# Extra TensorE transposes of the identity before and between the first useful ones

**Trace summary.** The page is one execution under the profiler, slowest core; times in us unless marked ns, Lnnn a source line. Parts: engine busy times, 40 slices in busy tenths (PEclk is TensorE's granted clock), DMA queues, the critical chain, the costliest instruction groups (busy, mean ns, idle before and its releaser), DMA issues.

```text
span 654.6 us, 16856 instructions
## 1 busy us (share of the span) xinstructions
PE 621.0 (95%) x4860; PEld 523.6 (80%) x4860; DVE 476.9 (73%) x2319; ACT 499.1 (76%) x1613; POOL 307.8 (47%) x350
## 2 busy tenths in 40 slices
PE   3878999999999999999999999999998999999997
PEld 2756788787878878888887878888677999999886
DVE  6577768757766775776776687676667988888884
ACT  3457776877786786877779678677776999999894
POOL 1242424334243343335344342545345877878774
PEclk9998999999999999999999999999999999999999
DMA  7226101001000100100010010013000100000001
GB/s 201 84 85 208 33 10 44 7 5 32 18 0 17 37 0 5 34 15 4 17 32 0 5 37 12 6 28 96 2 2 0 34 24 32 24 24 32 25 24 42
DMA packets 23601, 21.87 MB, mean 33 GB/s; under 512 B 4928, under 2 KB 22800, under 8 KB 23568
## 3 DMA queue, kind: packets, MB, share of 16 engines
q1 hardware_dynamic: 22752, 19.90, 10.2%
q10 hardware_dynamic: 816, 1.57, 0.7%
HBM read 10.23 MB, written 4.19 MB: 22 GB/s over the span
## 4 chain that ended last, share of the span: by engine, by line
PE 37%; ACT 20%; POOL 14%; issue 14%; DVE 13%; DVEq 1%; POOLq 0%; ACTq 0%
ACT probs L658 14%; POOL q L593 8%; PE ps_job L1135 7%; PE ps_job L1137 6%; PE ps_job L1136 6%; PE ps_y L1184 5%; PE ps_score L1154 4%; PE ps_pt L1165 4%; POOL probs L595 4%; DVE xn L930 3%; ACT y_hi L680 2%; POOL scale L599 2%; DVE probs L890 1%; DVE stats L914 1%; ACT pt L674 1%
## 5 line engine op out<-in xcount | busy, mean ns | idle before, releaser
L658 ACT ACTIVATE probs<-probs,neg_max 120x128 f32<-120x128 f32 (+3 forms) x544 | 206.9, 383 | 115.2 <-DVE neg_max L890 114.9
L566 POOL TENSOR_TENSOR probs<-probs,row_rec 120x512 f32<-120x512 f32 (+1 forms) x144 | 134.8, 956 | 280.0 <-DVE row_rec L901 280.0
L658 ACT ACTIVATION_READ_ACCUMULATOR probs<-probs,neg_max 120x1 f32 (+2 forms) x544 | 102.5, 188 | 0.0
L890 DVE CUSTOM_DVE_ANT_0 probs<-ps_score,mask_block 120x128 f32<-120x128 f32 (+1 forms) x416 | 92.5, 280 | 6.7 <-issue 6.6
L593 POOL TENSOR_TENSOR q<-w_raw,gain 128x1024 f32<-128x1024 f32 x32 | 77.0, 2405 | 37.3 <-ACT w_raw L723 37.3
L1184 PE MATMUL ps_y<-pt,v_all 128*64 128x240 f32 (+3 forms) x576 | 72.1, 371 | 10.8 <-ACT pt L670 6.6
L1154 PE MATMUL ps_score<-kb,q 64*120 64x128 f32 (+3 forms) x1088 | 77.8, 281 | 1.3 <-DVE neg_max L890 0.8
L1135 PE MATMUL ps_job<-wo_hi,y_hi 128*128 128x256 f32 x256 | 78.3, 306 | 0.3 <-DVE x_all L867 0.3
L1154 PEld LDWEIGHTS ps_score<-kb,q 64*120 64x120 f32 (+2 forms) x1088 | 64.4, 180 | 16.8 <-issue 9.8
L1137 PE MATMUL ps_job<-wo_hi,y_lo 128*128 128x256 f32 x256 | 72.3, 282 | 0.0
L1136 PE MATMUL ps_job<-wo_lo,y_hi 128*128 128x256 f32 x256 | 72.2, 282 | 0.0
(11 more groups left out here) (144 smaller groups left out, 1496.5 us busy)
## 6 DMA issues: line engine op xcount, KB each, us to landing
x_all<-in_L_attn_X_dram SPq DMA_DIRECT2D x8, 512.0 KB, 3.5
out_dram<-pt SPq DMA_DIRECT2D x32, 128.0 KB, 1.7
w_raw<-in_L_ffn_w_dram SPq DMA_DIRECT2D x2, 1024.0 KB, 5.9
v_all<-v_st SPq DMA_DIRECT2D x16, 112.0 KB
st_wq<-in_L_attn_Wq_dram ACTq DMA_DIRECT2D x1, 1024.0 KB, 6.8
st_wo<-in_L_attn_Wo_dram SPq DMA_DIRECT2D x4, 256.0 KB, 4.3
v_all<-v_st SPq DMA_DIRECT2D x16, 64.0 KB
v_all<-v_all SPq DMA_DIRECT2D x56, 4.0 KB
```

Source lines behind the costliest of these rows:

```text
L566: pool.tensor_tensor(p, p, row_rec[0:un.rows, un.slot, 0:2 * un.groups].unsqueeze(2) .to_broadcast([un.rows, 2 * un.groups, un.keys]), ALU ...
L658: last = act.activation(p, p, ACT.Exp, scale=-1.0, bias=neg_max[0:un.rows, un.slot, 2 * r + g:2 * r + g + 1], accum_out=row_sum[0:un.rows, ...
L890: last = dve.tensor_tensor_reduce(probs[0:un.rows, u // 2 % 3, un.slot, group, 0:un.keys], ps_score[g][0:un.rows, col:col + un.keys], mask ...
```

**Timings so far.**

- time, median of 3: 655.56 us
- profiled execution, its own time: 656.42 us
- its span in the trace: 654.6 us
- TensorE matmul busy: 621.0 us (95%)
- TensorE weight load busy: 523.6 us (80%)
- ScalarE busy: 499.1 us (76%)
- VectorE busy: 476.9 us (73%)
- mean granted TensorE clock: 0.995
- TensorE busy from 0 to 10 us: 0.45 us
- TensorE busy from 10 to 25 us: 13.26 us
- granted clock, 0 to 45 us: 1.00
- granted clock, 45 to 50 us: 0.69
- chain that ended last, by engine: PE 37%, ACT 20%, POOL 14%, issue 14%, DVE 13%

**Computes.**

```python
x = L0_attn_X                                            # (8, 512, 256)
x = x + _L0_attn_ref(_layernorm(x, axis=-1), Wq, Wk, Wv, Wo)
x = x + _L0_ffn_ref(_layernorm(x, axis=-1), ln1_g, ln1_b, w1, b1, ln2_g, ln2_b, w2, b2)

# inside _L0_attn_ref
Q = (X @ Wq).reshape(b, t, N_HEADS, d)
K = (X @ Wk).reshape(b, t, N_KV_HEADS, d)
V = (X @ Wv).reshape(b, t, N_KV_HEADS, d)
logits = jnp.einsum('bthd,bshd->bhts', Q * scale, K)
exp = jnp.exp(masked - mx) * M
P = exp / denom
Y = jnp.einsum('bhts,bshd->bthd', P, V)
return Y.reshape(b, t, N_HEADS * d) @ Wo
```

**Patch.** 36 transposes of the 128 x 128 identity are put behind the first transpose of TensorE, and 10 more behind the second X job of the phase PRE. They write 128 columns of the bank pair `ps_pt`, nothing reads them, they wait for nothing and signal nothing.

```diff
             pe.wait_ge(dist_ready, 1)
             pe.transpose(ps_score[0][:, 0:P], dist_t, ident[:, :]).then_inc(dist_mm, 1)
 
+            def keep_busy(n):
+
+                for _ in range(n):
+                    pe.transpose(ps_pt[:, 0, 0:P], ident[:, :], ident[:, :])
+
+            keep_busy(36)
+
             def split_matmul(dst, terms):
...
                         transpose_probs(b, d - 1)
                     for job in jobs_of(phase, d)[1:]:
                         job_product(phase, b, job)
+                    if phase == PRE and d == 4:
+                        keep_busy(10)
```

**After the run.** The edit hardly moved the run time (-0.42%).

The changed kernel takes 653.02 us (median of 6, 652.98 to 653.28) where the kernel before takes 655.70 us on the same chip (median of 6, 655.16 to 656.43). The ratio is 0.9958, 95% interval 0.9948 to 0.9968. Beside the experiments further down the kernel before was run again, and there its median was 656.19 us (26 executions, 655.04 to 656.47), 0.5 us above the 655.70 us of these six. The ratios of the experiments go by that set, and medians of the two sets can be compared only to about that 0.5 us.

What follows compares the result with a forecast made beforehand. TensorE was taken to set the pace in the first 25 us. Gains of 0.8 and 2.7 us less 0.3 us leave 3.2 us at the first scores, all reaching the end: 652.3 us, 8 chances in 10 for 650.6 to 654.9 us.

Steps and rivals of the forecast that it cites:

- That TensorE sets the pace up to the first scores: In the first 25 us TensorE was taken to set the pace, with waits of 6.75 us and 1.50 us.
- That transposes alone do not hold TensorE slow: Around 56 us before the change, four transposes take 1.12 us and four soon after 0.60 us.
- Eight useful transposes in 1.1 us and 0.8 us less up to the first product: If the clock has risen by 10.19 us, they take 1.1 us for 1.94 us; first projection 0.8 us earlier.
- Thirteen products with 0.2 us saved on each, 2.7 us: In the first projections, some thirteen slow products of 512 columns save 0.2 us each, 2.7 us.
- 0.3 us taken off because the 36 might end near 10.6 us: Before the useful transposes: with the last third fast the 36 end near 10.6 us, so 0.3 us is deducted.
- The 10 extra as mere filling of a free wait: Before the projections: the ten cost 1.2 us at the fast pace and fit into the wait of 1.50 us.
- The whole shift reaches the end: Behind the first scores lies a chain without slack from DMA; 3.2 us should reach the end, give or take 1 us.
- The way to the other side: At the start: all 36 run slow, useful transposes start 1.9 us late, projections stay slow, time about 657.5 us.

**Why the prediction was right.**

The main cause of the measured gain is the pace of TensorE in the first projections. Before, TensorE came out of an idle start, and thirteen products ran at 0.43 to 0.44 us, which is the level of 1.2 GHz (512 columns in 0.43 us). With the 46 extra transposes around the first useful ones they run at 0.23 us, the level of 2.4 GHz. This is worth 2.82 us of the 3.52 us by which the first scores start earlier, and the faster useful transposes bring the other 0.70 us.

- That TensorE sets the pace up to the first scores: right. The useful transposes started at 10.19 us before and at 10.20 us after, and with TensorE's pace changed in between the first scores came 3.52 us earlier.
- That transposes alone do not hold TensorE slow: right, but weakly founded. It was read from the trace before, where four transposes near 56 us took 1.12 us and four soon after 0.60 us; eight products had run just ahead of them. The 36, with only one transpose ahead of them, show it.
- Eight useful transposes in 1.1 us and 0.8 us less up to the first product: measured 1.06 us and 0.70 us.
- Thirteen products with 0.2 us saved on each, 2.7 us: measured 2.82 us.
- 0.3 us taken off because the 36 might end near 10.6 us, behind the arrival of the normed rows: this term was wrong, and what it measured is nothing: they ended near 9.4 us in the trace, 0.78 us before the rows came, and the useful transposes started at 10.20 us, as before (10.19 us). The pace rose between 7.5 and 8 us, when fewer were done than the two thirds that the estimate had kept slow, and a slow transpose was counted at 0.24 us where the starts are about 0.21 us apart (with the 10 alone the eight useful ones start at 10.20 us and the 10 at 11.93 us). With that term the forecast for the first scores was 3.2 us, and it was 3.52 us. The margin is thin all the same: in one execution with the 36 alone they ended at 10.12 us, and the useful transposes started at 10.25 us.
- The 10 extra as mere filling of a free wait: the cost was right, 1.25 us within the wait, but they were given no gain. Without them the time was 653.18 to 655.10 us, where it is 652.98 to 653.28 us with them: in the trace at 655.10 us the clock fell to 1.2 GHz some 0.1 us into the first product, in that at 653.32 us it did not, behind the same wait of 1.66 us. What differed is the work ahead: a first wait of 1.57 us in the one, none in the other. That this difference decides is argued from two traces, not shown.
- The whole shift reaches the end: right. With 66 transposes in place of 36 the useful work started 1.92 us later and the kernel took 1.88 us longer, at the same fast pace. In six different fillings of the start, eight traces in all (table below), the span is 629.4 to 629.8 us longer than the start of the first scores, which moved between 21.70 and 25.22 us. The later stretches at half clock, between 40 and 60 us, come at other times after the change, and that does not show in the span.
- The way to the other side, all 36 slow and the rows kept waiting: it did not come about. The cost it names is real: the 66 started the useful work 1.92 us late and cost as much.

| transposes at the start, in the gap | first scores, us | span, us | span less first scores |
|---|---|---|---|
| 0, 0 | 25.22 | 654.6 | 629.4 |
| 0, 0, second trace | 25.03 | 654.7 | 629.7 |
| 36, 10 | 21.70 | 651.2 | 629.5 |
| 36, 0 | 23.66 | 653.3 | 629.6 |
| 36, 0, second trace | 21.75 | 651.5 | 629.8 |
| 0, 10 | 23.22 | 652.7 | 629.5 |
| 18, 10 | 23.72 | 653.3 | 629.6 |
| 66, 10 | 23.62 | 653.1 | 629.5 |

The time came to 653.02 us for 652.3 us forecast. The medians differ by 2.7 us where the traces differ by 3.4 us. The profiled execution of before, at 656.42 us, was among its longest; others took down to 655.16 us on the same chip. In 26 further executions the kernel before had a median of 656.19 us, against which the gain would be 3.2 us; which of the two is nearer is open. What the shorter executions do otherwise is open too, as both traces of before are of the long kind. Without the wrong term of 0.3 us the sum would have given 652.06 us, further from the measured time, so part of the nearness is luck.

Another reading, that any early work wakes the engine for good, fell with 18 transposes in place of 36: the pace rose among them, they end at 6.64 us, and in the wait of 3.57 us that follows the clock fell again. The useful transposes take 1.94 us as before and the kernel 654.63 us, no less than with the 10 in the gap alone (654.48 us).

**What to carry to other kernels.**

Look at the distance between the starts of equal matmuls in the first microseconds and behind every long wait of TensorE. Where it is twice that of the steady state and TensorE sets the pace there, work that nothing reads can fill the wait, provided that it lasts up to the useful work, ends before the data is there, and also covers the short waits right behind; here 36 were enough, 18 bought nothing beside the 10, and 66 gave back 1.88 us. The filling needs some margin, as the pace rose anywhere between about 6 and 9 us with the work starting at 3.23 us each time. To know beforehand what such a gain is worth, find the first point that the rest hangs on, here the start of the first scores, and see whether anything behind it has slack.

**What the runs showed of the hardware.**

- fp32 transposes of 128 x 128 alone bring TensorE to its fast pace: from 4 to 7 per half microsecond, between 7.5 and 8 us, with nothing else on the engine. Back to back they start about 0.21 us apart at the slow pace and 0.11 us at the fast one (eight in 1.73 us and in 0.90 us up to the next start).
- The moment of the rise differs between executions with the same instructions: 36 transposes from 3.23 us on took 5.72, 6.18 and 6.89 us. The Trainium skill, "TensorE: Matmul & The Clock Gate", Part 1: The HAM clock gate, says that the gate's window runs free of the kernel's start and that the point of the rise therefore varies from run to run, by 500 ns either way. The three durations agree that it varies, but by more: the pace rose between 6 and 7 us, between 7.5 and 8 us, and between 8.5 and 9.5 us. The measurement decides.
- The fast pace can be lost behind short waits: with the 36 alone, waits of 1.57 and 1.66 us with 1.06 us of work between them were followed by the fall at 13.4 us in one execution. In another a wait of 1.66 us behind unbroken work was not.
- The granted clock in the records reads 1.00 in the slow stretch at the start of the program. It reads 0.50 only for a slow stretch that follows a recorded fall: 10 to 11 us with 18 transposes at the start in place of 36, where the eight useful ones took 1.94 us, the same as before with 1.00. A mean of 0.995 therefore hid thirteen slow products.
